# First attention of a four-layer kernel: the mask added in PSUM by TensorE, scores in halves, and head sums by column groups

**Profiler page.** How to read it: one execution, slowest core, us unless ns; L and a number is a source line. 1 busy time by engine, 2 the same in 40 slices (tenths; PEclk the granted TensorE clock), 3 DMA queues, 4 the chain that set the end, 5 groups by cost and what they waited for, 6 DMA issues and landing times.

```text
span 870.5 us, 16372 instructions
## 1 busy us (share of the span) xinstructions
PE 749.2 (86%) x4919; PEld 615.6 (71%) x4919; DVE 539.2 (62%) x1903; ACT 512.0 (59%) x1747; POOL 313.9 (36%) x376
## 2 busy tenths in 40 slices
PE   3787868677997989889999989989999998786597
PEld 1555656566985667677996677878778876676597
DVE  2576747364766788765546888775232056886675
ACT  2677556335766888754656555567544248663375
POOL 2333243253770435352451443432010014242355
PEclk9998787678998999998999999999999999887599
DMA  7992773022427100001216750000000050000121
GB/s 233 219 205 99 273 214 118 16 87 81 109 66 253 62 13 13 2 17 42 80 43 164 210 176 1 2 1 1 1 1 1 1 194 1 1 17 10 51 72 47
DMA packets 36101, 69.54 MB, mean 80 GB/s; under 512 B 7392, under 2 KB 25952, under 8 KB 32176
## 3 DMA queue, kind: packets, MB, share of 16 engines
q1 hardware_dynamic: 30384, 57.98, 22.9%
q0 software_dynamic: 4768, 9.91, 3.5%
q10 hardware_dynamic: 864, 0.62, 0.2%
HBM read 58.39 MB, written 37.67 MB: 110 GB/s over the span
## 4 chain that ended last, share of the span: by engine, by line
PE 49%; DVE 13%; ACT 6%; POOL 5%; issue 4%; DMA 2%; SPq 0%; POOLq 0%; DVEq 0%; ACTq 0%
PE bank L1235 10%; PE bank L1103 7%; PE bank L1207 6%; PE bank L1186 5%; PE bank L1068 4%; PE bank L1016 3%; DVE s_xn L1397 3%; PE bank L1082 3%; POOL xs_L L2113 2%; ACT s_S L1908 2%; POOL ys_L L2120 2%; DVE s_total L1450 1%; PE bank L1244 1%; PE bank L1028 1%; PE bank L1180 1%
## 5 line engine op out<-in xcount | busy, mean ns | idle before, releaser
L2086 POOL TENSOR_TENSOR s_S<-s_S,s_inv 128x462 f32<-128x462 f32 (+2 forms) x123 | 100.9, 838 | 144.6 <-DVE s_inv L1453 143.0
L1082 PEld LDWEIGHTS bank<-s_ident,s_S 128*128 128x128 f32 (+2 forms) x560 | 74.8, 156 | 66.6 <-issue 34.3
L1082 PE MATMUL bank<-s_ident,s_S 128*128 128x128 f32 (+2 forms) x560 | 98.6, 304 | 21.7 <-POOL s_S L2086 10.8
L1068 PE MATMUL bank<-s_A,s_xTq 128*128 128x462 f32 (+2 forms) x256 | 105.3, 508 | 4.7 <-ACT s_S L1908 1.7
L1928 ACT ACTIVATE s_PT<-bank 128x384 f32<-128x384 f32 (+2 forms) x176 | 84.3, 490 | 42.5 <-PE bank L1082 42.1
L1103 PE MATMUL bank<-s_VW,s_PT 128*128 128x128 f32 (+2 forms) x800 | 105.1, 290 | 0.0
L1103 PEld LDWEIGHTS bank<-s_VW,s_PT 128*128 128x128 f32 (+2 forms) x800 | 101.0, 206 | 0.0
L2113 POOL DMA_INDIRECT xs_L<-s_xn,s_sli x64 | 62.3, 973 | 59.4 <-DVE s_sli L1565 40.3
L1908 ACT ACTIVATE s_S<-bank,s_peak 128x77 f32<-128x77 f32 x192 | 60.8, 350 | 4.8 <-DVE s_peak L1439 4.6
L1975 ACT ACTIVATE s_hT<-bank,s_b1T 128x128 f32<-128x128 f32 x184 | 52.3, 370 | 18.0 <-PE bank L1207 16.6
L2120 POOL DMA_INDIRECT ys_L<-s_yb,s_yi x43 | 41.3, 960 | 43.7 <-DVE s_yb L1682 24.9
(11 more groups left out here) (246 smaller groups left out, 1729.2 us busy)
## 6 DMA issues: line engine op xcount, KB each, us to landing
xs_L<-xs_L SPq DMA_DIRECT2D x24, 1122.0 KB, 27.1
s_xe<-xs_L SPq DMA_DIRECT2D x85, 66.0 KB
s_moe<-in_L_w SPq DMA_DIRECT2D x2, 2048.0 KB, 10.5
s_moe<-in_L_w SPq DMA_DIRECT2D x8, 512.0 KB, 7.3
s_yb<-ys_L SPq DMA_DIRECT2D x12, 256.0 KB, 3.4
s_arena<-in_L_w SPq DMA_DIRECT2D x2, 1024.0 KB, 6.0
s_arena<-in_L_h SPq DMA_DIRECT2D x2, 1024.0 KB, 9.4
s_b2bc<-in_L_b SPq DMA_DIRECT2D x2, 512.0 KB, 23.4
```

Of the source, the lines that this page charges most:

```text
L1068: mm(bank[b][:, 0:(h1 - h0) * KEYS], xTq_of(L, n)[:, i % 4, :], A[:, n, h0 * KEYS:h1 * KEYS], start=True, stop=True).then_inc(scores.up(L, ...
L1082: w = turn(bank[b][0:m, P * (t - t0):P * (t - t0) + P], S[s][:, P * t:P * t + m], ident)
L2086: p.tensor_tensor(val, val, rep(inv[s][:, h0:h1], KEYS, 2), ALU.mult).then_inc(normed.up(L, i, k), 1)
```

**Timings so far.**

| | us |
|---|---|
| time, median of 3 runs (865.84 to 870.57) | 866.91 |
| profiled execution, its own time | 872.23 |
| span of the profiled execution | 870.5 |

**Reference program.**

```python
def _L0_xattn_ref(query, key, value, mask, Wq, bq, Wk, bk, Wv, bv, Wo, bo):
    q = _split_heads(query @ Wq + bq)      # (4, 16, 512, 8)
    k = _split_heads(key @ Wk + bk)        # (4, 16, 77, 8)
    v = _split_heads(value @ Wv + bv)
    scores = jnp.einsum('bhqd,bhkd->bhqk', q, k) * scale
    scores = scores + mask * -1000000000.0
    attn = jax.nn.softmax(scores, axis=-1)
    x = jnp.einsum('bhqk,bhkd->bhqd', attn, v)
    x = x.transpose(0, 2, 1, 3).reshape(query.shape[0], -1, D)
    return x @ Wo + bo
...
x = x + _L0_xattn_ref(_layernorm(x, axis=-1), ctx_1024, ctx_1024, mask_1x1xSxS2_fk1, ...)
x = x + _L0_ffn_ref(_layernorm(x, axis=-1), ...)
```

**Change tried.** The mask times -1e9 is made once for each of the four mask tiles in two parts in a 32-bit type that TensorE multiplies faster (`F32R`): `mh` is rounded by ScalarE and `ml` is the remainder, by VectorE. Each score bank now starts with two products of an identity with `mh` and `ml`, and the scores are added on top; S comes in two pieces of two banks each. VectorE takes the peaks straight from PSUM, ScalarE takes sixteen exponentials of 77 columns from PSUM with the peak as bias. The sums of all heads are twelve more products in four column groups with a table `hk`, which leaves every sum already spread over its head's channels; VectorE takes the reciprocal of that whole 128 x 128 block. The `sum` and `spread` pieces and the GpSimd pieces of E are gone. The third group of transposes is copied out by VectorE, as are the value weights (`vw0`), which ScalarE copied before. `Wo` moves from the transposes' banks into the sums' bank. The order of the pieces changes as shown.

```diff
 def first_order(s):
-        out = [("S", 0, 0, 0)] if s == 0 else []
+        out = [("S", 0, s, 1), ("E", 0, s, 0)]
         if s:
-            out += [("T", 0, s - 1, q) for q in range(3)]
-        if s < NT:
-            out += [("E", 0, s, 0)]
-        out += live(s, ("div", 2), ("Wo", 2))
-        if s < NT:
-            out += [("E", 0, s, 1)]
-        out += live(s, ("add", 0, 2), ("O", 0, 1), ("sum", 1))
+            out += [("T", 0, s - 1, 1), ("T", 0, s - 1, 2)]
+        out += live(s, ("div", 2), ("Wo", 2)) + [("E", 0, s, 1)]
         if s + 1 < NT:
             out += [None] * ((s + 1) % 4 == 0) + [("S", 0, s + 1, 0)]
-        return out + live(s, ("spread", 1))
+        return out + [("T", 0, s, 0)] + live(s, ("add", 0, 2), ("O", 0, 1))
...
-    woven(before(0, 0), [])
+    put("mask", 0)
+    for piece in before(0, 0):
+        if not isinstance(piece, int):
+            put(*piece)
+        if piece == ("xt", "q", 0, 0):
+            for n in range(1, 4):
+                put("mask", n)
...
 TensorE, S
-                    for j in range(4):
+                    for j in (2 * k, 2 * k + 1):
                         free(j)
-                    for j in range(4):
+                        mm(bank[j][:, 0:4 * KEYS], identr, mh[:, i % 4, :], start=True, stop=False)
+                        mm(bank[j][:, 0:4 * KEYS], identr, ml[:, i % 4, :], start=False, stop=False)
+                    for j in (2 * k, 2 * k + 1):
                         w = mm(bank[j][:, 0:4 * KEYS], xTq_of(0, n)[32 * j:32 * j + 32, i % 4, :],
-                               A[32 * j:32 * j + 32, n, 0:4 * KEYS], start=True, stop=True)
-                        empty[j] = moved.at(0, i, j // 2)
+                               A0[32 * j:32 * j + 32, n, :], start=False, stop=True)
+                        empty[j] = probs.at(0, i, k)
...
 TensorE, O
-                    for t in range(5):
-                        w = mm(bank[b][:, P:P + 8], PT[k][:, 5 + t, :], hk[:, t, :], start=t == 0, stop=t == 4)
+                    for r in range(3):
+                        for j, t in enumerate(FIRST_OF):
+                            w = mm(bank[b][32 * j:32 * j + 32, P:2 * P], hk[:, 3 * j + r, :], PT[k][:, t + r, :],
+                                   start=r == 0, stop=r == 2)
...
-            elif kind == "spread":
-                i, = at
-                pe.wait_ge(*wide_made.at(i))
-                b = bank_t[piece]
-                free(b)
-                turn(bank[b][:, 0:P], wide[i % 2], ident).then_inc(spread_sum.up(i), 1)
-                empty[b] = rs_made.at(i)
...
 VectorE, mask
+                v.scalar_tensor_tensor(ml[:, n, :].rearrange("p (h k) -> p h k", k=KEYS), rep(mk0[:, n, :], 4, 1), -1e9,
+                                       mh[:, n, :].rearrange("p (h k) -> p h k", k=KEYS).bitcast(F32), ALU.mult,
+                                       ALU.subtract).then_inc(mask_low.up(n), 1)
...
 VectorE, E
-                    v.tensor_tensor(half.rearrange("p (a h k) -> p a h k", a=2, k=KEYS),
-                                    banks[:, 2 * k:2 * k + 2, 0:4 * KEYS].rearrange("p a (h k) -> p a h k", k=KEYS),
-                                    rep(rep(mk0[:, i % 4, :], 4, 1), 2, 1), ALU.add).then_inc(moved.up(0, i, k), 1)
-                    dve.wait_ge(*moved.at(0, i, k))
-                    v.tensor_reduce(peak[s][:, h0:h1], half.rearrange("p (h k) -> p h k", k=KEYS), AX, ALU.max,
-                                    negate=True).then_inc(peaks.up(0, i, k), 1)
+                    v.tensor_reduce(peak[s][:, h0:h1].rearrange("p (a h) -> p a h", a=2),
+                                    banks[:, 2 * k:2 * k + 2, 0:4 * KEYS].rearrange("p a (h k) -> p a h k", k=KEYS), AX,
+                                    ALU.max, negate=True).then_inc(peaks.up(0, i, k), 1)
...
 VectorE, div
-                dve.wait_ge(*rs_made.at(i))
+                v.reciprocal(rs[i % 2], bank[bank_o["O", 0, i]][:, P:2 * P]).then_inc(own.up(), 1)
+                again()
...
 ScalarE, mask
+                a(mh[:, n, :].rearrange("p (h k) -> p h k", k=KEYS), rep(mk0[:, n, :], 4, 1), ACT.Copy,
+                  scale=-1e9).then_inc(mask_high.up(n), 1)
...
 ScalarE, E
-                if L == 0 and k:
-                    act.wait_ge(*lowered.at(i))
-                    a(S[s][:, HALF0:HALF0 + 8 * KEYS], S[s][:, HALF0:HALF0 + 8 * KEYS],
-                      ACT.Exp).then_inc(probs.up(0, i, k), 1)
+                if L == 0:
+                    act.wait_ge(*peaks.at(0, i, k))
+                    for token in s_room(L, i):
+                        act.wait_ge(*token)
+                    for h in range(8):
+                        o, c = HALF0 * k + h * KEYS, h % 4 * KEYS
+                        w = a(S[s][:, o:o + KEYS], bank[2 * k + h // 4][:, c:c + KEYS], ACT.Exp,
+                              bias=peak[s][:, h0 + h:h0 + h + 1])
+                    w.then_inc(probs.up(0, i, k), 1)
...
 GpSimd
-            elif kind == "E" and at[0] == 0 and at[2] == 1:
-                pool.wait_ge(*peaks.at(0, i, 1))
-                p.tensor_tensor(val, val, rep(peak[s][:, 8:16], KEYS, 2), ALU.add).then_inc(lowered.up(i), 1)
-            elif kind == "spread":
-                pool.wait_ge(*inverted.at(i))
-                p.tensor_copy(wide[i % 2].rearrange("p (h d) -> p h d", d=8),
-                              rep(inv[nth[0, i] % 3], 8, 2)).then_inc(wide_made.up(i), 1)
```

More of the change, by code:

```diff
@@ L207, in before @@
         d = 2 if L == 3 else 1
-        norm = norm_rows("q", L, g, (6 * d, 16 * d))
+        norm = norm_rows("q", L, g, (6 * d, 16 * d) if L else (4, 10))
         out = []
@@ L217, in before @@
         if L == 0:
-            out += [("xb", g), 6, ("wq", g)]
+            out += [*[("xb", g)] * (g > 0), 4, ("wq", g)]
         return out + ([("load", f"L{L + 1}k")] if g == 3 and L < 3 else [])
@@ L373, in finish @@
             choice, rest = upto(("route", 0, 2, 6), rest)
-            now(("div", z - 1), ("Wo", z - 1), ("T", 0, z, 0))
+            now(("div", z - 1), ("T", 0, z, 1), ("T", 0, z, 2), ("Wo", z - 1))
             add(z - 1)
-            now(("T", 0, z, 1), ("T", 0, z, 2), *choice, ("O", 0, z), ("sum", z), ("spread", z), *rest[:1],
-                *norm("r", 3, 1, 2), ("div", z), ("Wo", z), *rest[1:], *late, *norm("r", 3, 3, 4, 5, 6, 7))
+            now(*choice, ("O", 0, z), *rest[:1], *norm("r", 3, 1, 2), ("div", z), ("Wo", z), *rest[1:], *late, *norm("r", 3, 3, 4, 5, 6, 7))
             add(z)
@@ L497, in make_plan @@
     put("v0")
-    woven(before(0, 0), [])
+    put("mask", 0)
[5 more added lines that the diff above has]
+                put("mask", n)
     def values(n):
         out = [("a0", n), 5] if n else []
-        out += [("vbd", n), 6]
+        out += [("vbd", n), *[("xb", 0)] * (n == 0), 6]
         for q in range(len(spans(0))):
@@ L506, in make_plan @@
     put("a0", 0)
+    put("S", 0, 0, 0)
     woven(values(0), [])
@@ L599, in body @@
     bank_s = {p: n % 4 for n, p in enumerate(nth_s)}
-    bank_t = ring(("xt", "wq", "T", "spread", "Wo"), (4, 5))
+    bank_t = ring(("xt", "wq", "T"), (4, 5))
     bank_o = {p: bank_s["S", p[1], NT - 1, 0] if p[1] and p[2] == NT - 2 else 6 for p in plan if p[0] == "O"}
@@ L636, in body @@
     hfour = put("hfour", [P, 4])
-    hk = put("hk", [P, 5, 8])
+    hk = put("hk", [P, 12, 32])
     iota8 = put("iota8", [P, 8])
@@ L705, in body @@
     VW = put("VW", [P, NB, 10, P])
+    at_a = top[0]
     A = put("A", [P, NB, 16 * KEYS])
+    A0 = put("A0", [P, NB, 4 * KEYS], at=at_a)
+    mh, ml = (put(f"m{n}", [P, 4, 4 * KEYS], F32R, at=at_a + 16 * KEYS * 4 * (1 + m)) for m, n in enumerate("hl"))
+    identr = put("identr", [P, P], F32R, at=at_a + 16 * KEYS * 4 * 3)
     at_s = top[0]
@@ L799, in on_dve_vwt, with turned_on_dve @@
         return (n * len(spans(L)) + q) % 2 == 1 if L == 3 else n == NB - 1
+    def turned_on_dve(L, i, q):
+        return L == 0 and q == 2
     def halved():
@@ L814, in body @@
     scores, turned, att_sum = signal("scores", "S"), signal("turned", "T"), signal("att_sum", "O")
-    spread_sum, wo_sum = signal("spread_sum", "spread"), signal("wo_sum", "Wo")
+    wo_sum = signal("wo_sum", "Wo")
     gates, counted, tallied = signal("gates", "route", 0), signal("counted", "route", 9), signal("tallied", "sched", 0)
@@ L832, in body @@
     kept = signal("kept", "own", 1)
-    moved = signal("moved", (a for a in events("E") if a[0] in (0, 2)))
+    mask_low, vw0_made = signal("mask_low", "mask"), signal("vw0_made", "vw0")
+    pt_dve = signal("pt_dve", (a for a in events("T") if turned_on_dve(*a)))
+    moved = signal("moved", (a for a in events("E") if a[0] == 2))
     peaks = signal("peaks", (a for a in events("E") if a[0] != 2))
-    inverted = signal("inverted", "sum")
     shifted = signal("shifted", (a for a in events("E") if a[0] != 2 and GROUPS[a[0]][a[2]][0] < SHIFTED[a[0]]))
@@ L851, in body @@
     scaled = signal("scaled", "down")
-    rs_made = signal("rs_made", "spread")
```

(104 more changed lines are left out.)

2 lines of the change are left out of this document (removed).

**Outcome.** Run time went up by 2.8%.

The changed kernel takes 892.51 us (median of 10 runs, 887.73 to 896.32) against 868.64 us for the kernel before in the same comparison: a ratio of 1.0276, 95% interval 1.0247 to 1.0305, about 24 us slower.

The account below looks back on a forecast made before the run. The prediction took TensorE to bound each first-attention tile at 8.2 to 8.4 us against 8.8, saving 6 to 9 us over fifteen steps, with tail gain and mask-making cost equal at about 1.5 us: 860 us, range 848 to 873.

Parts of the forecast that it names:

- VectorE falls to about 3.7 us with a full-width reciprocal; neither binds.: First attention, per tile: VectorE at about 3.7 us and ScalarE at about 6.8 us would not limit the tile.
- A TensorE-bound tile of 8.2 to 8.4 us.: First attention: TensorE work of about 7.2 us plus about 1 us side work sets each tile, against 8.8 before.
- start and tail were to cancel: First attention: last tile's tail loses two GpSimd hops, about 1.5 us; making the mask parts first costs as much.
- Mask products, 0.235 us each, 1.9 us a tile.: First attention scores: each 308-column mask product costs 308/512 of 0.39 us, 0.235 us; eight add 1.9 us a tile.
- TensorE's waits for GpSimd, 16.6 us, as a gain.: First attention: 16.6 us of TensorE idle time before the transposes spreading the reciprocals, waiting on GpSimd, would go away.
- Making the mask parts first costs 1.5 us.: Making the mask parts first costs as much as the last tile's tail saves, about 1.5 us.
- The named way to a slower kernel, a granted clock that stays near 0.7 under more TensorE work, 876 us.: First attention: clock staying at 0.7 makes a tile about 9.4 us, kernel about 876; slower by over 0.5% given 0.20.

Follow-up runs that it names:

- the altered order: Changed kernel with the division moved ahead of the transposes and the output product behind the next tile's first-half scores; 868.76 us, ratio 0.9966 to the kernel before.

**Why the prediction was wrong.**

The main cause of the 24 us is one place in the order of the first attention: the division of tile s-2 stands behind VectorE's copy of the third transposes of tile s-1. With the division alone moved ahead of these transposes the kernel took 860.57 us, a ratio of 0.9908 to the kernel before, where the change as made has 1.0276. That is 32 us for one moved piece, with the same products and copies. The other way to take the copy out of the division's way, giving it back to ScalarE, was not run.

- *The step that failed: "VectorE falls to about 3.7 us with a full-width reciprocal; neither binds."* This was said of busy times, and they were right: two peaks (0.79 us each), reciprocal (0.95), division (0.29), copy (0.42) and addition (0.28) come to 3.5 us a tile, and VectorE is busy 87 us in the first attention against 95.9 before. But that is not what decides. VectorE takes its queue in order. Its copy of the third transposes, which ScalarE did before, cannot start until TensorE has made them; VectorE stood 52.1 us before that copy, with division and next peaks queued behind it. TensorE then stood 24.9 us before the output product and ScalarE 50.4 us before exponentials, of which 10.0 fall at the start (below). The forecast added up engines' work and did not walk through one step in queue order. The Trainium skill ("TensorE: Matmul & The Clock Gate", section "Architectural detail: the array is 16× 32×32, not 1× 128×128") says that ScalarE and VectorE are strictly first in, first out; the trace agrees, with 4.74 us of standing before one copy, up to 151.88 us, while the sums for the division had been formed by 149.6.
- *A TensorE-bound tile of 8.2 to 8.4 us.* Measured 10.2 us by the starts of the divisions, against 9.1 before. With the division moved alone it is 7.9 us, with the output product moved too 8.3 us. So the sum of a tile's work was near the mark once the order lets it count. That the kernel with the division moved takes the forecast 860 us is in part luck: its tile gains 1.2 us where 0.4 to 0.6 were forecast, and its start loses 10.7 us where start and tail were to cancel.
- *Mask products, 0.235 us each, 1.9 us a tile.* The price was scaled from the 0.39 us that a 512-column product lasts, but such products overlap: in the changed kernel they start 0.23 us apart. At the faster spacing four mask products take 0.76 us up to the next product, so eight take 1.5 us; at the slower one they take 1.3 us, so eight take 2.6 us. Over sixteen tiles that is 24 to 42 us. Leaving them out saved 14 to 16 us of the kernel's time, in the order as made and in the altered order alike, so only a part of it shows.
- *TensorE's waits for GpSimd, 16.6 us, as a gain.* They went away. What taking GpSimd out is worth by itself is open: the kernel before without GpSimd in the chain ran between 854.58 and 879.83 us, with a median no lower than that of the kernel before.
- *Making the mask parts first costs 1.5 us.* That term did no harm: the first scores start at 22.3 us against 22.2 before. The term that the forecast left out is the start of the moved copies. VectorE took over the copies of the value weights too, and stood 5.9 us before three of them with the first peaks queued behind, so these come at 29.7 us where the first masked copy came at 23.7, and without the mask products still at 29.0. The first division comes 12.6 us later than before, 8.0 without the mask products, and 10.7 with the division moved early. No run gave the value weights' copies back to ScalarE, so how much of this is theirs stays open. With the division moved, fifteen steps shorter by 1.2 us give 18 us, the start takes 10.7 back, and the first attention ends 7.6 us earlier than before; the kernel is 7.7 us faster by the medians, but only 4.3 us shorter in the two profiled executions.
- *The named way to a slower kernel, a granted clock that stays near 0.7 under more TensorE work, 876 us.* The kernel became slower, but not on this way: with the added work the first attention was granted 0.83 against 0.81 before. With the same products and the division moved it was granted 0.95, and with the mask products left out and the waits kept 0.82, so the mask products did not bring the lower clock here. That the waits as such make the clock fall was not tried by itself; that both go with the division's place was.

**What to carry to other kernels.**

When a copy moves to another engine, look at what stands behind it in that engine's queue: a piece that waits for the producer of this step delays everything later, and it takes one walk through a step in queue order to see it. A sum of busy times finds the engine with most work; it does not find a chain in which three engines each wait for the one before. Put work whose inputs are a step old ahead of work whose inputs are made in this step.

**What the runs showed of the hardware that was not expected.**

Where TensorE waited more, the same instructions also ran longer. In the first attention the same 1335 or 1336 instructions were busy 151.2 us where TensorE waited 24.9 us for the division, in pieces of at most 2.5 us, and 126.2 us where it waited 4.7 us. Six kernels order in the same way: with 25 to 26 us of that wait the granted clock was 0.83 and 0.82 (as made, and without mask products), with under 5 us it was 0.95 and 0.92 (division earlier, output product later), 0.92 (both pieces moved) and 0.88 (both moved, without mask products). Taken over the whole kernel and all measured runs the two lie closer: 0.919 to 0.935 as made and 0.934 to 0.951 with the division earlier. This is an ordering within one family of kernels and no rule: the kernel before without GpSimd in the chain waited 7.1 us for its division and was granted 0.76, and no run changed the waits without changing the order or the work. Two stretches of the changed kernel show the two levels. The columns are start and end, us, then busy us and instructions of PE, PEld, DVE, ACT, POOL; granted clock; DMA share; GB/s.

```profile
153.50:159.20 5.70, 5.65 (x74) 4.09 (x74) 1.99 (x4) 4.54 (x18) 2.88 (x3) 1.00 0.98 322
163.20:165.80 2.60, 2.60 (x9) 1.53 (x9) 0.28 (x3) 1.11 (x6) 0.00 (x0) 0.50 0.00 0
```

In the first, at 1.00 (2.4 GHz), the later mask products of a group of four follow each other after 0.14 us (the second comes 0.23 to 0.25 us after the first); in the second, at 0.50 (1.2 GHz), after 0.26 us. Before each of the two stretches TensorE had stood 1.71 us for the division, up to 153.55 and up to 161.79 us, so one such wait does not settle which level follows. The Trainium skill ("TensorE: Matmul & The Clock Gate", section "HAM oscillation — how this bites in real kernels") describes a kernel in which TensorE idles briefly between groups of products, often enough that the clock goes back and forth between its two levels. The ordering of the six kernels agrees with that, with pauses of at most 2.9 us for the division; the 0.76 of the kernel before without GpSimd in the chain does not follow from these waits alone.

The faster spacing also starts late. The window of the changed kernel from 21 to 36 us reads a granted clock of 1.00, but its mask products in order of time show the slow spacing up to 41 us and the fast one from 46.5 us on:

```profile
21.00:36.00 15.00, 11.40 (x39) 7.19 (x39) 5.60 (x17) 3.86 (x18) 0.00 (x0) 1.00 0.88 189
```

```profile
33.14 0.46 PE L1070 MATMUL bank<-s_mh,s_identr 128*128 128x308 f32 x1
33.40 0.46 PE L1071 MATMUL bank<-s_ml,s_identr 128*128 128x308 f32 x1
...
46.68 0.30 PE L1070 MATMUL bank<-s_mh,s_identr 128*128 128x308 f32 x1
46.83 0.30 PE L1071 MATMUL bank<-s_ml,s_identr 128*128 128x308 f32 x1
```

The starts are 0.26 us apart in the first pair and 0.15 us in the second. In that first part the spacing of the products tells the level, and the column does not. So the granted clocks given above for the first attention count its first 25 us as 1.00; from 47 us on they are 0.81 (as made) and 0.79 (without mask products) against 0.94, 0.90, 0.90 and 0.85, and the order is the same.
